# Turns of the identity at the start, earlier maxima, and a reordered tail and ramp in a graph layer on one core

**Profiler page.** The page is one execution under the profiler, slowest core; times in us unless marked ns, Lnnn a source line. Parts: engine busy times, 40 slices in busy tenths (PEclk is TensorE's granted clock), DMA queues, the critical chain, the costliest instruction groups (busy, mean ns, idle before and its releaser), DMA issues.

```text
span 1003.9 us, 14508 instructions
## 1 busy us (share of the span) xinstructions
PE 899.7 (90%) x4934; PEld 780.1 (78%) x4934; DVE 751.4 (75%) x1465; ACT 582.9 (58%) x1210; POOL 377.2 (38%) x410
## 2 busy tenths in 40 slices
PE   6699699999989988897645799999999999999997
PEld 5477588888877877786534687999988888888986
DVE  5968788877676677787796788775565777777867
ACT  2370266667556566575244666767566667676764
POOL 1377677777777777777773000000000000000000
PEclk9879799999999999899768799999999999999999
DMA  9744445445445455445663002000010000000013
GB/s 307 255 111 124 134 126 141 140 141 141 125 140 141 126 140 140 128 137 141 171 190 97 1 25 80 5 1 32 1 32 1 11 22 2 31 1 1 1 39 89
DMA packets 51176, 92.18 MB, mean 92 GB/s; under 512 B 9780, under 2 KB 33384, under 8 KB 51083
## 3 DMA queue, kind: packets, MB, share of 16 engines
q0 software_dynamic: 18768, 52.88, 19.2%
q1 hardware_dynamic: 31596, 37.86, 12.1%
q10 hardware_dynamic: 719, 0.27, 0.1%
HBM read 84.30 MB, written 6.68 MB: 91 GB/s over the span
## 4 chain that ended last, share of the span: by engine, by line
PE 48%; POOL 23%; DVE 11%; issue 11%; ACT 5%; DMA 2%; DVEq 0%; POOLq 0%; ACTq 0%
POOL G L501 23%; PE bank L1044 9%; PE bank L1046 9%; PE bank L1045 9%; PE bank L917 3%; PE bank L842 3%; PE bank L1110 2%; PE bank L1113 2%; PE bank L952 2%; PE bank L873 1%; PE bank L1111 1%; PE bank L1112 1%; ACT hid L746 1%; DMA G<-projected_rows,src_l 1%; DVE G L1436 1%
## 5 line engine op out<-in xcount | busy, mean ns | idle before, releaser
L501 POOL DMA_INDIRECT G<-projected_rows,src_l x391 | 372.9, 954 | 137.6 <-issue 116.1
L746 ACT ACTIVATE hid<-bank,faff 128x512 f32<-128x512 f32 (+2 forms) x224 | 157.3, 722 | 107.0 <-PE bank L1046 105.2
L917 PE MATMUL bank<-G,oh 128*128 128x264 f32 x782 | 187.2, 398 | 22.3 <-DVE G L1436 22.2
L917 PEld LDWEIGHTS bank<-G,oh 128*128 128x128 f32 x782 | 152.7, 197 | 50.2 <-DVE G L1436 23.5
L1436 DVE TENSOR_TENSOR G<-G,bank 128x3072 f32<-128x3072 f32 (+1 forms) x33 | 109.1, 3307 | 0.0
L1726 DVE TENSOR_TENSOR hil<-hid,hil 128x1024 fp32r<-128x1024 f32 (+2 forms) x56 | 60.8, 1086 | 44.6 <-ACT hil L756 44.6
L952 PE MATMUL bank<-feat_rows,wqkv 128*128 128x256 f32 (+1 forms) x312 | 77.0, 392 | 18.1 <-ACT TT_odd L622 7.9
L1044 PE MATMUL bank<-frh,ew 128*128 128x512 f32 (+3 forms) x228 | 84.1, 369 | 2.4 <-DVE frl L1701 1.7
L952 PEld LDWEIGHTS bank<-feat_rows,wqkv 128*128 128x128 f32 x312 | 59.8, 199 | 29.5 <-ACT TT_odd L622 9.1
L1045 PE MATMUL bank<-frl,ew 128*128 128x512 f32 (+3 forms) x228 | 82.6, 362 | 0.0
L1046 PE MATMUL bank<-frh,ew 128*128 128x512 f32 (+3 forms) x228 | 82.6, 362 | 0.0
(11 more groups left out here) (343 smaller groups left out, 2010.5 us busy)
## 6 DMA issues: line engine op xcount, KB each, us to landing
dstb<-targets SPq DMA_DIRECT2D x32, 384.0 KB, 3.8
G<-projected_rows,src_l POOLq DMA_INDIRECT x391, 2.8
projected_rows<-sums SPq DMA_DIRECT2D x25, 132.0 KB, 2.4
x_in<-in_x SPq DMA_DIRECT2D x3, 1024.0 KB, 11.2
out<-feat_rows SPq DMA_DIRECT2D x23, 128.0 KB, 2.2
feat_rows<-in_xT SPq DMA_DIRECT2D x2, 1024.0 KB, 11.1
U<-in_x SPq DMA_DIRECT2D x4, 512.0 KB, 6.5
TT<-in_W SPq DMA_DIRECT2D x8, 256.0 KB, 3.3
```

The source lines that it names most:

```text
L501: g.indirect_dma_start(out=G[slot][:, c, :], out_offset=None, in_=table[:, :], in_offset=bass.IndirectOffsetOnAxis(ap=src_l[:, grp, c:c + ...
L746: A.activation(hid[layer][:, m, 0:cols], bank[2 * layer + m][:, 0:cols], ACT.Relu, bias=faff[:, 2 * layer + 1, j:j + 1], scale=faff[:, 2 * ...
L917: ins = T.matmul(b_seg[g % 2][:, 0:ROW], oh[g % 2][:, c, :], G[g % SLOTS][:, c, :], start=(c == 0), stop=(c == ch - 1))
```

**Timings so far.**

- median of three runs: 1006.24 us (1005.44 to 1006.73)
- profiled execution: 1005.9 us, span 1003.9 us
- mean granted TensorE clock over the span: 0.954
- busy: TensorE, VectorE, ScalarE, GpSimd: 90%, 75%, 58%, 38% of the span
- projection of the tiles: from 12.4 us to 37.9 us
- gathers: from 41.4 us to 537.6 us
- tail and ramp: from about 540 us to 670 us
- steps behind the ramp: from 670 us to the end

**Computes.**

```python
xn = layernorm(x)
h  = (xn @ W + b).reshape(n, 8, 32)                 # projection
e  = leaky_relu(h_src[src] + h_trg[trg], 0.2)       # two small heads of h
a  = exp(e - max(e)) / (segment_sum(exp(e), trg) + 1e-10)
gnn = segment_sum(h[src] * a, trg)                  # self loops included
x  = x + gnn + mix(xn)                              # mix: batch norm, linear attention over 32-channel groups
y  = layernorm(x)
w  = softmax(mean over the batch of 1 (y) @ Wr + br)
x  = x + sum over 8 experts of w[e] * (relu(bn(relu(bn(y @ W1[e])) @ W2[e])) @ Wo[e] + bo[e])
```

**Patch.** Six pieces come together.

- On TensorE, `keep_busy` issues turns of the identity matrix into a bank that nothing reads yet: 24 of them between the signal that the identity is ready and the wait for the centred weights, and ten more between the products on the weights and the wait for `wx_ready`, ahead of the first projected tile.
- The turn and the spreading product of the largest head value move ahead of the eight first turns of x on TensorE; on VectorE the reduction moves ahead of `small_norms`.
- The five small vector operations move from behind the first shifts to directly behind the centring of the weights.
- In the tail the product L1008 moves behind `sums` of the last group, `node_rows(1)` is split so that `rstd(0)` stands between its halves, and `turn2` waits for each tile of its pair and not for both.
- In the ramp `features_of` of blocks 3, 4 and 5 moves into `hidden(n, 0)` of the odd steps 5, 7 and 9, between the activations and the cast; block 6 stays where it was (step 11).
- `rest_rows_of` of the same blocks moves ahead of `rest_of(n + 1, 0)` on VectorE; blocks 2 and 6 stay where they were.

```diff
+WARM = 24
+WARM_TOO = 10
@@ hidden(n, layer)
                 if layer == 0:
-                    if n == RAMP - 3:
-                        features_of(BLOCKS - 1)
+                    if n % 2 and 4 < n < RAMP - 1:
+                        features_of((n + 1) // 2)
@@ ScalarE, steps
-                if not odd and 1 < b < BLOCKS - 2:
-                    features_of(b + 1)
@@ TensorE
+            def keep_busy(count):
+                for _ in range(count):
+                    T.transpose(bank[7][:, 0:P], ident[:, :], ident[:, :])
+
             pe.wait_ge(s["idn"], 1)
+            keep_busy(WARM)
             pe.wait_ge(s["wt_ready"], 1)
...
+            keep_busy(WARM_TOO)
             pe.wait_ge(s["wx_ready"], 3)
             for t in range(NT):
                 project(t)
...
             pe.wait_ge(s["hst_done"], NT)
+            pe.wait_ge(s["cm_in"], 1)
+            T.transpose(b_hte[0:2, 0:P], mx2[:, 0:2], ident[:, :]).then_inc(s["cm_tr"], 1)
             pe.wait_ge(s["consts"], 6)
+            pe.wait_ge(s["cm_red"], 1)
+            T.matmul(b_hte[:, 256:257], ones[0:2, :], mxr[:, :], start=True, stop=True).then_inc(s["cm_mm"], 1)
             pe.wait_ge(s["xs_ready"], 1)
...
             for t in range(TURNED):
                 turn(t)
-            pe.wait_ge(s["cm_in"], 1)
-            T.transpose(b_hte[0:2, 0:P], mx2[:, 0:2], ident[:, :]).then_inc(s["cm_tr"], 1)
             pe.wait_ge(s["rng_ready"], 1)
             T.matmul(b_v[:, 0:4 * NG], ones[0:NG, :], rng_d, start=True, stop=True).then_inc(s["rng_mm"], 1)
-            pe.wait_ge(s["cm_red"], 1)
-            T.matmul(b_hte[:, 256:257], ones[0:2, :], mxr[:, :], start=True, stop=True).then_inc(s["cm_mm"], 1)
@@ last group
+                sums(g)
+                if g == NG - 1:
                     pe.wait_ge(s["mx_red"], 1)
                     T.matmul(b_hte[:, 256:257], ones[0:1, :], mxr[0:1, :], start=True, stop=True).then_inc(s["mx_mm"], 1)
-                sums(g)
@@ turn2
-                pe.wait_ge(s["xs2_ready"], t + n)
...
                 for j in range(n):
+                    pe.wait_ge(s["xs2_ready"], t + j + 1)
@@ VectorE
             ins.then_inc(s["wt_ready"], 1)
+            V.tensor_copy(col_f[:, :], col_i[:, :])
...
+            V.tensor_copy(row_f, row_i)
...
             ball_ratio()
+            dve.wait_ge(s["cm_tr"], 1)
+            V.tensor_reduce(mxr[:, :], b_hte[0:2, 0:P], AX.X, ALU.max).then_inc(s["cm_red"], 1)
             small_norms()
             row_scales()
             largest()
             smallest()
-            dve.wait_ge(s["cm_tr"], 1)
-            V.tensor_reduce(mxr[:, :], b_hte[0:2, 0:P], AX.X, ALU.max).then_inc(s["cm_red"], 1)
             dve.wait_ge(s["cm_mm"], 1)
...
-            V.tensor_copy(col_f[:, :], col_i[:, :])
...
-            V.tensor_copy(row_f, row_i)
             dve.wait_ge(s["edges"], 16 * 6)
@@ VectorE, tail and steps
             statistics(0)
-            node_rows(1)
+            weigh_rows(1)
             rstd(0)
+            residual(1)
             statistics(1)
...
-                if n in (2, RAMP - 4):
+                if not odd and 0 < b < BLOCKS - 1:
                     rest_rows_of(b + 1)
...
-                if not odd and 1 < b < BLOCKS - 2:
-                    rest_rows_of(b + 1)
```

More of the change, by code:

```diff
@@ L1195, in _ @@
             ins.then_inc(s["wt_ready"], 1)
+            V.tensor_copy(col_f[:, :], col_i[:, :])
+            link(V.tensor_scalar(low_i[:, :], col_i[:, :], 3 * NX, None, ALU.bitwise_and))
+            link(V.tensor_scalar(low[:, :], low_i[:, :], 2 * NX, None, ALU.is_equal))
+            V.tensor_scalar(keep[:, :], low[:, :], -2.0, 1.0, ALU.mult, ALU.add)
+            V.tensor_copy(row_f, row_i)
             def row_stats(t):
@@ L1311, in _ @@
             V.tensor_copy(dk[:, :, 1], b_o[:, F:F + KC])
-            V.tensor_copy(col_f[:, :], col_i[:, :])
-            link(V.tensor_scalar(low_i[:, :], col_i[:, :], 3 * NX, None, ALU.bitwise_and))
-            link(V.tensor_scalar(low[:, :], low_i[:, :], 2 * NX, None, ALU.is_equal))
-            V.tensor_scalar(keep[:, :], low[:, :], -2.0, 1.0, ALU.mult, ALU.add)
-            V.tensor_copy(row_f, row_i)
             dve.wait_ge(s["edges"], 16 * 6)
@@ L1668, in node_rows, with weigh_rows @@
             def node_rows(i):
+                weigh_rows(i)
+                residual(i)
+            def weigh_rows(i):
                 first_, n = PIECES[i]
@@ L1674, in node_rows, with residual @@
                 link(V.tensor_tensor(y, y, winv[:, ts, :][:, :, :, None].broadcast_to([P, n, H, DH]), ALU.mult))
+            def residual(i):
+                first_, n = PIECES[i]
+                ts = slice(first_, first_ + n)
                 m = mixed[:, ts]
-                dve.wait_ge(s["rows_added"], b + 1)
+                dve.wait_ge(s["rows_added"], max(i - 1, 0) + 1)
                 link(V.tensor_tensor(m, m, ACC[:, ts, 0:F].rearrange("p t (c n) -> p t c n", c=KC), ALU.add))
```

**Effect.** Run time went down by 0.56%.

The changed kernel took **1000.5 us**, median of six runs (999.06 to 1002.46), beside 1006.26 for the kernel before in the same rounds: a ratio of 0.9944, 95% interval 0.9931 to 0.9957, so 5.8 us faster. The profiled execution was its fastest, 999.06 us with a span of 997.0; the one of before has 1003.9, so 6.9 us of span are to be found.

A forecast was written before the change was run, and what follows sets the result against it. Gathers in sequence, then TensorE products, were taken to bound the kernel, with the whole set-up deciding the gather at 136.39 us. Set-up -4.4, tail -0.8 and ramp -1.6 made -6.8 us: 999.4 us, range 996.0 to 1003.0.

The forecast's parts named there:

- Part 1, the turns: Set-up on TensorE: the identity turns bring the clock's rise forward, so the last projected tile is scaled 1.5 us earlier.
- I take it that the clock is low again near 10.3: Set-up: after 1.2 us of nothing and mostly narrow products, TensorE's clock falls again, so the ten turns take 2.1 us.
- The bounds, -3.3 and +1.5: Limits for the turns' effect: -3.3 us if the clock stays high, up to +1.5 if the turns leave it low.
- the clock stays high: Rival: the clock is high from the turns to the last projected tile, 1.8 us better, 997.6 us; chance 0.12.
- The rival that turns don't raise the clock: Set-up: the turns give +1.1 us instead of -1.5, so the kernel takes 1002.0 us; chance 0.22.
- Part 2, the order: Set-up: maxima and small operations earlier remove VectorE's 3.84 us wait; TensorE reaches its place at 64.3 2.4 us earlier.
- -0.5 for the phase: Products from 107.53 us on meet the clock's rise at another phase, -1 to +0.5 us; -0.5 taken.
- GpSimd itself could be there up to 4.5 + 1.5 = 6.0 earlier, so it doesn't absorb it: Gather at 136.39 us: GpSimd's own pace leaves 6.0 us of room, so the 4.4 us set-up gain passes on.
- 400.3 us with no room: From the gather at 136.39 to 536.65 us, 318 steps of 1.26 us; an earlier start brings the tail equally forward.
- Part 3, the tail: Tail: product order, split row operation and waits per tile bring the first expert product 0.8 us earlier; bounds -0.2 and -1.3.
- Part 4, the ramp: Ramp: TensorE's 1.49 us wait for block 4's low rows goes, plus 0.3 idle; -1.6 us, bounds -3 and +1.
- the slower rival: Ramp: ScalarE and VectorE stop for TensorE's turns, hidden parts come up to 3.9 us later per step; 1012.7 us, chance 0.06.

The follow-up runs named there:

- the first execution: The changed kernel's first profiled execution, of three with the same program; 999.06 us, where the median of six runs was 1000.5 us.
- the two other executions of the same program: The changed kernel profiled again twice, without any edit; medians 1000.43 and 1002.33 us, profiled times 1000.37 and 1003.73 us.
- `filled`: Changed kernel with 34 identity turns ahead of the weights and 4 behind them instead of 24 and ten; 999.85 us, ratio 0.9929.
- `turns_only`: The kernel before with nothing added but the 24 and the ten identity turns; 1005.10 us, ratio 0.9987.
- `old_tail`: Changed kernel with the old tail: L1008 ahead of the sums, `node_rows(1)` in one, one wait for each pair; 1001.52 us, ratio 0.9957.
- `old_ramp`: Changed kernel with `features_of` and `rest_rows_of` of blocks 3 to 5 back in their old places; 1001.31 us, ratio 0.9962.
- `warm_tail`: Changed kernel plus 56 identity turns behind the last sums and 14 between the two halves of the row turns; 999.24 us, ratio 0.9932.
- `warm_norm`: Changed kernel plus 22 identity turns behind the batch norm's variances, ahead of the first mixing products; 999.32 us, ratio 0.9934.
- `first_only`: Changed kernel without the ten turns behind the products on the weights, keeping the 24; 1001.41 us, ratio 0.9948.

**Why the prediction was right.**

Foretold were 999.4 us in 996.0 to 1003.0; measured were 1000.5. The five stretches of the first execution put the working to the test: first gather -1.7, first to last gather -3.5, last gather to collection +0.1, to the first expert product -0.6, ramp -1.0, and the other 0.2 in rounding and behind it: -6.9 of span, foretold -6.8. That the sum fits to 0.1 is in part luck. Set-up and gathers together gave 0.8 more than the -4.4 foretold, tail and ramp 0.8 less than their -2.4, and the two other executions of the same program have 0.7 and 3.9 us more of span. The mechanisms are what the runs bear out.

**Part 1, the turns (-1.5).** In the first execution nearly every number came out: turns to 7.4 (7.3), the clock low again near 10.6 (10.3), ten turns of 2.05 us (2.1), first product at 12.1 (12.5), last tile at 36.18 (36.4). But the step "I take it that the clock is low again near 10.3" made a rule of what is one of several courses. It held in three executions of nine, and in a fourth the clock was low before the weights were turned. In nine executions with these turns the first product came between 10.9 and 12.1 or, once, at 14.4, and the first gather between 38.5 and 41.8. The bounds, -3.3 and +1.5, hold all of them (against 41.42: -2.9 to +0.4), and the mean of the three executions of the changed kernel is -1.4. What the prediction left out is a bad course, seen once: the clock rises early, so the turns end early, and behind the wait that opens before the weights the clock is low again. The rival "the clock stays high" had its mechanism right, in five executions of nine, and its price too high. The last tile does come 1.5 to 1.8 us earlier than at 36.2 in them, but the first gather, which waits for the stores, 1.0 to 1.25 (38.5 to 38.7 against 39.76), and the changed kernel's own such execution took 1000.4 us, not 997.6.

**The rival that turns don't raise the clock** falls. The weights' turns take 0.66 us with turns ahead of them and 1.09 without, in the same code, and the 34 turns of `filled` themselves pass from 421 to 272 ns. The Trainium skill, "TensorE: Matmul & The Clock Gate", section "Part 4: PE-mode transpose", has it that a transpose doesn't count as busy for the clock gate; for these fp32 turns the measurement says otherwise. By the rule this part would have given +0.7 to +1.5, where `turns_only` has a ratio of 0.9987 [0.9978, 0.9995], which excludes a cost of that size.

**Part 2, the order (-2.4, and -0.5 for the phase).** The experiment gives 2.7. In the trace: no wait before the reduction, the long shift at 57.73 ("near 58"), and the batch norm 3.0 us earlier once the last tile's share is taken off. One step was wrong: "GpSimd itself could be there up to 4.5 + 1.5 = 6.0 earlier, so it doesn't absorb it". From first to 73rd gather it took 95.0 us before and 91.4 to 92.2 in the changed kernels, of which up to 0.3 is the wait for messages that is left. So its waits hid 3.1 to 3.7 us of margin, not 4.5: the rest went into single slow gathers, of which the execution before had few. The forecast gain just fits under this bound. Of what comes behind the last store no more than about 0.3 us can still be had in the gathers; beyond that only an earlier first gather can bring them forward. And "400.3 us with no room" isn't exact: from the 73rd to the last gather are 400.3 us in the execution before and 400.3 to 401.5 in the others, so up to 1.2 us of a gain can be lost there, as in `filled`. In the first execution nothing was.

**Part 3, the tail (-0.8).** The runs give 0.65. The split and the waits per tile gave what they were costed at, 0.7 and 0.5, and 0.56 of that was lost before the first expert product; the prediction had said that VectorE's low part stands behind the second pair's statistics, and from the collection to its start are 9.18 us, beside 9.72 in `old_tail`, so 0.54 of the 1.21 passes there; the product's place gave nothing (-0.1 foretold).

**Part 4, the ramp (-1.6).** 1.0 against before, 1.4 against `old_ramp`; the wait at block 4 is gone, `second` didn't begin to wait for VectorE, and the slower rival had nothing for it. Over the 110 us that begin 0.54 us behind the first expert product, TensorE is busy 108.24 us, beside 106.49 before and 106.72 in `old_ramp`. The wait was sized rightly (1.49 us foretold, 1.7 gone in the group of the earlier trace rows's product); why only 1.0 of it shows against this execution before, and 1.6 against `turns_only`, stays open. The phase of the clock's rise behind the tail differs between them and is a candidate.

What stays open is why the clock rises among the first turns in one execution and behind the 24th in another.

**What to carry to other kernels.**

Read an execution as a sum of a few stretches between landmarks, and let each part of a joined change show itself in the stretch that it should move: that told parts of 0.7 us apart where medians of runs differed by 2 us for nothing. Filler work for the clock is best sized so that it reaches up to the work that it warms also when the clock rises early and the filler gets faster. Sized by the slow level it left a hole of 2.59 us in one execution of nine, the clock was low behind it, and the filler only delayed; the two kernels with 34 turns there had a wait of 0.68 us and none. And work that is made faster is worth only what the next engine in the chain had in hand: ask who is late next before paying for it, as in the first expert layer, where 1.0 us of TensorE became 0.1.

**What the runs showed of the hardware that was not expected.**

- The moment at which the clock rises is not the program's. With the same 24 turns from 2.13 us on it rose before 5 us in one execution, near 6 us in `warm_tail`, and near 7 us or only behind the last turn in others; through the same narrow products behind them it was kept in some executions and lost in others.
- Behind a wait of 2.59 us TensorE was low at once, in `warm_norm` behind one of 3.38 us. Behind waits of 0.51 to 1.08 us the weights' turns were still high in all executions; where the clock was lost, it was 1.8 to 3 us later, in the narrow products, in the turns behind them or in the first projecting products (`first_only`), and mostly where the wait had been the longer one.
- Single gathers take up to 1.4 us instead of 0.94. Some stand at fixed places: the steps behind the 184th, 366th and 367th take 1.5 to 1.6 us in all fourteen executions. Beyond 1.25 us for each step and the waits for messages, the first 60 took 0.5 us in the execution before and 1.0 to 1.65 in all others, whether the gathers began at 38.6 or at 41.8. The cause stays open.
